# Order of the opening work and of the first tick in a gated cross-attention block

### What is the reference?

```python
def block(x, ctx, pos, mask, g_xattn, g_ffn, Wq, Wk, Wv, Wo, A_w, B_w, Wq_w, keys):
    n = layernorm(x)                              # 32 x 64 tokens of 512
    q, k, v = n @ Wq, ctx @ Wk, ctx @ Wv          # 32 query heads, 8 key/value heads of 128
    q, k = rope(q, pos), rope(k, pos)
    s = q @ k.T / sqrt(128)                       # inside each of the 32 sequences of 64
    a = softmax(where(mask == 0, -1e9, s)) @ v
    x = x + tanh(g_xattn) * (a @ Wo)
    n = layernorm(x)
    top, idx = top_k((n @ Wq_w.T) @ keys.T, 16)   # of 64 experts
    gate = scatter(softmax(top), idx)
    z = (n @ A_w.T) * repeat(gate, 8)
    return x + tanh(g_ffn) * 2 * (z @ B_w.T)
```

### What was edited?

Each pair of token tiles gets a semaphore of its own, and the statistics wait for the pair that they read. On POOL the inverse root of the first variance stands ahead of the low part of the first key/value weights. On DVE the low part of the first context piece moves behind the first two normalisations, and that of the second piece behind the fourth; the low part of the first query weights moves behind all four token tiles. In the first tick the copy of the transposed probabilities stands ahead of the last two token tiles, on PE and on ACT, and ACT makes the high parts of the third and fourth context pieces after the copies of the attention output. Nothing that is computed changes.

```diff
-        x_landed = [sem(f"x_landed{i}") for i in range(GROUPS)]
+        x_landed = [sem(f"x_landed{i}") for i in range(2 * GROUPS)]
...
-                    sp.dma_start(resid[:, 2 * i:2 * i + 2, :], x[:, 2 * i:2 * i + 2, :]).then_inc(x_landed[group], 16)
+                    sp.dma_start(resid[:, 2 * i:2 * i + 2, :], x[:, 2 * i:2 * i + 2, :]).then_inc(x_landed[i], 16)
...
             gather(0, 0)
+            inverse_root(0)
             wkv_part(1)
-            inverse_root(0)
...
# scalar engine, iteration
-                    if first and half == 0 and s == 0:
-                        piece_part(0, 2)
-                        piece_part(0, 3)
...
-                    if turning and tables is None:
+                    start = first and half == 0 and s == 0
+                    if turning and tables is None and not start:
                         turned_hi(turning[0], turning[1])
                         turned_hi(turning[0], turning[1] + 1)
...
                     nc.scalar.copy(prob_t[:, :], soft_ps[:, :]).then_inc(probs_copied, 1)
-                    if tables is not None:
+                    if tables is not None or start:
                         turned_hi(turning[0], turning[1])
                         turned_hi(turning[0], turning[1] + 1)
...
                         nc.scalar.copy(o_hi_v[pair][:, b], attn_v[b]).then_inc(o_hi_ready, 1)
+                    if start:
+                        piece_part(0, 2)
+                        piece_part(0, 3)
...
# vector engine, group_stats
                 for t in range(GT):
+                    if j < GROUPS and t % 2 == 0:
+                        dve.wait_ge(x_landed[2 * j + t // 2], 16)
                     nc.vector.bn_stats(stats[:, t, :], tokens_of(j, t)).then_inc(stats_ready, 1)
...
# vector engine, opening
             moments(0)
-            first_piece_lo(0)
+            dve.wait_ge(tanh_ready, 1)
+            nc.vector.tensor_scalar(gate_gain[:, 2:3], gate_gain[:, 1:2], FFN_SCALE, None, ALU.mult).then_inc(gain_ready, 1)
             normalise(0, 0)
             normalise(0, 1)
-            first_piece_lo(1)
-            dve.wait_ge(tanh_ready, 1)
-            nc.vector.tensor_scalar(gate_gain[:, 2:3], gate_gain[:, 1:2], FFN_SCALE, None, ALU.mult).then_inc(gain_ready, 1)
+            first_piece_lo(0)
             token_lo(0, 0)
             normalise(0, 2)
             token_lo(0, 1)
             normalise(0, 3)
+            first_piece_lo(1)
+            token_lo(0, 2)
+            token_lo(0, 3)
             dve.wait_ge(wq_hi_ready[0], 1)
             nc.vector.tensor_tensor(flat3(wq_lo[:, 0]), first_wq[0], flat3(wq_hi[:, 0]).bitcast(F32),
                                     ALU.subtract).then_inc(wq_lo_ready[0], 1)
-            token_lo(0, 2)
-            token_lo(0, 3)
...
# tensor engine, iteration
-                    elif turning:
-                        turn_tile(turning[0], turning[1], None if start else n)
-                        turn_tile(turning[0], turning[1] + 1, None if start else n)
+                    elif turning and not start:
+                        turn_tile(turning[0], turning[1], n)
+                        turn_tile(turning[0], turning[1] + 1, n)
...
                     done.then_inc(probs_turned, 1)
+                    if start and s == 0:
+                        turn_tile(turning[0], turning[1], None)
+                        turn_tile(turning[0], turning[1] + 1, None)
```

More of the change, by code:

```diff
@@ L721, in group_stats @@
                 dve.wait_ge(var_ready, j)
-                if j < GROUPS:
-                    dve.wait_ge(x_landed[j], 32)
-                elif j < 4:
+                if GROUPS <= j < 4:
                     dve.wait_ge(x_rest_landed, 16)
-                else:
+                elif j >= 4:
                     dve.wait_ge(y_added, [KVH * TILES, KVH * TILES, NIT * TILES - GT, NIT * TILES][j - 4])
                 for t in range(GT):
+                    if j < GROUPS and t % 2 == 0:
+                        dve.wait_ge(x_landed[2 * j + t // 2], 16)
                     nc.vector.bn_stats(stats[:, t, :], tokens_of(j, t)).then_inc(stats_ready, 1)
```

### Where does the old version spend its time?

The page is one execution under the profiler, slowest core; times in us unless marked ns, Lnnn a source line. Parts: engine busy times, 40 slices in busy tenths (PEclk is TensorE's granted clock), DMA queues, the critical chain, the costliest instruction groups (busy, mean ns, idle before and its releaser), DMA issues.

```text
span 1229.0 us, 21538 instructions
## 1 busy us (share of the span) xinstructions
PE 1205.4 (98%) x7984; PEld 991.3 (81%) x7984; DVE 753.9 (61%) x1329; ACT 483.7 (39%) x767; POOL 471.3 (38%) x278
## 2 busy tenths in 40 slices
PE   5899999999999999999999999999999999999998
PEld 4788888888888888888888888888888888888877
DVE  6867555655555656567665565655565555776654
ACT  4543434343443434355433444343434343431110
POOL 6542435343343424375343434243534334521000
PEclk9999999999999999999999999999999999999999
DMA  7410201011010101122111101010101111100001
GB/s 243 153 53 18 70 17 57 28 34 51 34 51 20 65 0 68 35 83 84 41 52 35 53 17 53 15 68 17 67 19 34 51 34 51 33 29 18 35 35 52
DMA packets 19354, 60.69 MB, mean 49 GB/s; under 512 B 2544, under 2 KB 2672, under 8 KB 19184
## 3 DMA queue, kind: packets, MB, share of 16 engines
q1 hardware_dynamic: 18080, 57.43, 13.5%
q0 software_dynamic: 768, 2.10, 0.6%
q10 hardware_dynamic: 464, 0.60, 0.1%
HBM read 55.92 MB, written 4.19 MB: 49 GB/s over the span
## 4 chain that ended last, share of the span: by engine, by line
PE 97%; DVE 1%; ACT 1%; DMA 1%; POOL 0%; issue 0%; SPq 0%; DVEq 0%; ACTq 0%
PE proj_ps L1057 17%; PE proj_ps L1059 16%; PE proj_ps L1058 16%; PE y_ps L1057 11%; PE y_ps L1059 11%; PE y_ps L1058 11%; PE soft_ps L1248 6%; PE attn_ps L1313 6%; PE soft_ps L1290 2%; PE soft_ps L1136 1%; PE attn_ps L1073 1%; PE soft_ps L1199 1%; DMA resid<-x_dram 1%; PE proj_ps L1177 0%; ACT x_hi L543 0%
## 5 line engine op out<-in xcount | busy, mean ns | idle before, releaser
L437 POOL TENSOR_TENSOR swapped<-swapped,sin_t 128x512 f32<-128x512 f32 x160 | 237.3, 1483 | 601.6 <-ACT swapped L574 599.8
L1057 PE MATMUL proj_ps<-x_hi,wq_hi 128*128 128x512 f32 x512 | 211.3, 413 | 0.0
L1057 PE MATMUL y_ps<-wo_hi,o_hi 128*128 128x512 f32 x512 | 202.8, 396 | 0.0
L1059 PE MATMUL proj_ps<-x_hi,wq_lo 128*128 128x512 f32 x512 | 201.4, 393 | 0.0
L1058 PE MATMUL proj_ps<-x_lo,wq_hi 128*128 128x512 f32 x512 | 200.1, 391 | 0.0
L1059 PE MATMUL y_ps<-wo_hi,o_lo 128*128 128x512 f32 x512 | 199.8, 390 | 0.0
L1058 PE MATMUL y_ps<-wo_lo,o_hi 128*128 128x512 f32 x512 | 199.7, 390 | 0.0
L806 DVE SCALAR_TENSOR_TENSOR resid<-y_ps,gate_gain,resid 128x512 f32<-128x512 f32 x128 | 95.7, 748 | 148.4 <-PE y_ps L1059 148.4
L668 ACT CAST o_hi<-attn_ps 128x512 fp32r<-128x512 f32 x128 | 68.7, 588 | 280.2 <-PE attn_ps L1313 280.2
L895 DVE TENSOR_TENSOR soft<-soft_ps,mask_bias 128x512 f32<-128x512 f32 x64 | 44.3, 692 | 163.5 <-PE soft_ps L1248 163.3
L794 DVE TENSOR_TENSOR q_rot<-proj_ps,swapped 128x512 f32<-128x512 f32 x128 | 87.9, 687 | 86.9 <-POOL swapped L437 74.8
(11 more groups left out here) (128 smaller groups left out, 1873.2 us busy)
## 6 DMA issues: line engine op xcount, KB each, us to landing
raw<-wo_dram SPq DMA_DIRECT2D x32, 512.0 KB, 3.5
raw<-wq_dram SPq DMA_DIRECT2D x30, 512.0 KB, 3.2
raw<-wkv_dram SPq DMA_DIRECT2D x15, 512.0 KB, 3.2
raw<-ctx_t_dram SPq DMA_DIRECT2D x8, 512.0 KB, 6.8
out_dram<-q_rot SPq DMA_DIRECT2D x16, 256.0 KB, 2.0
resid<-x_dram SPq DMA_DIRECT2D x4, 512.0 KB, 9.1
resid<-x_dram SPq DMA_DIRECT2D x1, 2048.0 KB, 10.2
raw<-a_t_dram SPq DMA_DIRECT2D x2, 512.0 KB, 3.5
```

Source lines behind the costliest of these rows:

```text
L437: nc.gpsimd.tensor_tensor(swapped[:, u % 2, :], swapped[:, u % 2, :], sin_t[:, g * GROUP:(g + 1) * GROUP], ALU.mult).then_inc(sin_done, 1)
L1057: nc.tensor.matmul(ps, l_hi, r_hi, start=begin and i == 0, stop=False)
L1059: done = nc.tensor.matmul(ps, l_lo, r_hi, start=False, stop=end and i == len(parts) - 1)
```

### How fast was the old version?

| what | us |
|---|---|
| time, median of three (1230.2 to 1231.0) | 1230.66 |
| profiled execution, its own time | 1230.82 |
| its span in the trace | 1229.0 |
| PE busy | 1205.4 (98%) |
| DVE busy | 753.9 (61%) |
| ACT busy | 483.7 (39%) |
| POOL busy | 471.3 (38%) |

### Did it help?

The kernel needs nearly the same time, 0.29% less.

The changed kernel took 1227.77 us (median of 14 runs, 1226.63 to 1228.23), against 1230.90 us (14 runs, 1230.18 to 1232.44) for the kernel before. The medians are 3.1 us apart and the means 3.6 us (1231.02 and 1227.47); the ratio over all runs is 0.9971, 95% interval 0.9963 to 0.9979. The changed kernel's runs lie on two levels, five at 1226.6 to 1226.9 us and nine at 1227.5 to 1228.2, and its median is on the upper one. The profiled execution is the fastest of its 14: 1226.63 us, span 1224.8 us. So its trace shows 4.2 us of gain in the span, and 1.1 us of that isn't there in the median.

What follows compares the result with a forecast made beforehand. PE was taken to bound the kernel (98% busy). About 3.9 us from the first tick and 0.3 us from the opening summed to 4.2 us, so 1226.4 us, 8 in 10 between 1223.8 and 1229.2.

Steps and rivals of the forecast that it cites:

- The tick: First tick, copy of the probabilities put first: about 3.0 us of waiting and 0.9 us of clock, together about 3.9 us.
- 3.0 us of waiting and slow scores: First tick: attention products near 42.75 instead of 45.64 us, next projection near 45.6 instead of 48.6, about 3.0 us won.
- the clock behind: PE clock of 0.86 and 0.95 after the idle stretch: 1.7 us lost, about 0.9 of it after the products.
- The context low parts: Low parts of context pieces three and four on POOL: 2 to 3 us later, still just ahead of the key projection.
- The opening: Before the first tick: first normalisation 2 to 3 us sooner, DVE up to 2.35 us of waiting; 0.3 us kept.
- the first context low part: DVE's opening: POOL's 2.35 us weight instruction falls on it and the normalisations, which seem to exclude that instruction.

Runs made afterwards that it cites:

- TensorE started early: The changed kernel with 34 more transposes of the unit matrix on PE ahead of its first token tile: 1227.43 us, ratio 0.9975.

### Why the prediction came out as it did

The time fell by 3.1 us, to 1227.77 us. The main cause is the first tick: ScalarE no longer makes two context casts (1.99 us) and two token casts ahead of the copy of the probabilities for which TensorE waits. With the tick's part of the change alone the kernel took 1227.20 us against 1230.63 us, and from the first scores to the end of the execution the four traces with that part need 1194.4 to 1194.6 us, where the two with the old order of the tick need 1198.1.

**The tick, forecast as 3.9 us, measured as 3.6.** It was said that the attention products would start right behind a copy at 42.1 us, that the rotated query and the token low parts would then each hold TensorE up for a moment, as they did (0.56, 0.37 and 0.24 us in place of one wait of 3.42), and that 3.0 us of waiting and slow scores would go, with 0.9 us more from the clock behind. In the traces the second tick's first projection starts 15.91 us after the first scores before (48.63 - 32.72) and 12.99 us after (45.11 - 32.12): 2.9 us. The other 0.7 us are three matmuls at half clock that now run at full clock; this is the term put at 0.9 us. It was sized as the clock missing in two windows (1.7 us) less what the slow scores take of it, and the granted clock was indeed at 0.50 from 47 to 50 us; but the scores, made of 64-column matmuls, took 1.97 us instead of 1.15 there and not twice as long, and in all the lowered clock cost 1.4 us. The parts are told apart by two runs: with the context casts moved alone 2.9 us of the 3.6 were won; with the wait left as it was but filled with useless matmuls, which keeps the clock at 1.00, 1.4. So 1.4 us of the 3.6 are clock and 2.2 are waiting.

**The context low parts, forecast as 2 to 3 us later and still in time, were in time.** They end at 50.7 us on GpSimd, and TensorE takes up the key projection that reads them at 50.7 us and waits for nothing.

**The opening, forecast as 0.3 us of gain, is the step that failed.** It was what would be left of a first normalisation 2 to 3 us sooner after up to 2.35 us of waiting for GpSimd's weight instruction. That much was put rightly: the root and the sum of the means shorten (1.97 to 1.05 us, 1.23 to 0.17 us), the first normalisation starts 2.7 to 3.4 us sooner in four traces, and then the weight instruction makes VectorE's two normalisations take 3.03 us instead of 1.00; the first context low part behind them, of which the same was feared, took 1.21 us as before. The Trainium skill ("SBUF — State Buffer", section "Who interferes with whom") says that a VectorE instruction in a two-port mode, or one with two inputs in SBUF while GpSimd reads SBUF, shares a pair of ports with GpSimd, that whichever issues first holds it for the whole instruction, and that "Issue order, not op shape, decides who blocks". The trace agrees, GpSimd's instruction having started 0.05 us earlier. What was missed lies further on: the low part of the first query weights was moved behind the last two token tiles, and so one of the second group's 128x4 instructions and the first mask start just behind a product with the sine on GpSimd, and wait it out (1.26 and 1.36 us instead of 0.16 and 0.42). The forecast put nothing for this. From the first query projection to the first scores the new opening needs 10.8 us where the old one needs 10.2; with that one instruction put back it is 10.2 again, and the kernel took 1227.19 us. That 0.6 us takes back what is won ahead of the first query projection, 0.6 to 0.9 us between traces in which TensorE speeds up about equally soon. With the opening's part alone the kernel took 1231.64 us against 1230.63 us, ratio 1.0006 (0.9997 to 1.0015): a gain of 0.4 us at most, and perhaps a loss.

Whole executions say the same, less sharply. Take from a kernel's median the time that its own trace has from the first scores to the end (the profiled execution's time less the start of the first scores), and what is left is the start of the first scores in a middling run. It comes to 32.5 to 32.8 us with the old opening (six medians, of four kernels), to 33.3 with the change, 33.6 with the opening alone, 33.0 with the change and TensorE started early, and 32.7 with the query weights put back. With means in place of medians it is 32.6 to 32.9 with the old opening and 33.0 with the change. So no gain of the opening shows in whole executions: in the changed kernel it comes out as a cost of 0.5 us or a little more by the medians and of 0.4 us at most by the means, and alone as a cost of 0.6 to 1.0 us. That 3.6 less 0.5 gives the 3.1 us between the medians follows from the way this is reckoned and is no second proof. The trace of the changed kernel alone would have told another story, as its opening gains 0.6 us there: it is the fastest of 14 runs, and one of the traces with the old opening differs from another by 1.3 us at that point.

**What stays open.** By the traces the new opening should break even (0.6 to 0.9 us won, 0.6 lost), and the whole executions put it at no gain or a loss; the difference isn't explained. With the query weights put back the first scores should come 0.6 to 0.9 us earlier than before, and the median shows nothing of it. Nor is it settled what puts the changed kernel's runs on two levels, 1226.6 to 1226.9 and 1227.5 to 1228.2 us: with TensorE at full speed from the first tile on, the runs still spread from 1226.9 to 1228.8 us. The kernel before has a spread of another kind: in 47 of its runs whose granted clock is on record, the 11 with a mean of 1.000 took 1229.1 to 1230.3 us and the four with 0.997 took 1232.4 to 1232.6. So the clock that it loses may differ from run to run, and the 1198.1 us from the first scores to the end, found in two traces, needn't hold for each run.

### What carries over to other kernels?

Where one engine's stream feeds the engine that bounds the kernel, put the copy that is waited for ahead of casts that nobody needs yet; and count the clock behind the wait too, as a wait may cost more than its length. When an instruction is moved on VectorE, look at what its followers will now stand beside on GpSimd, even the tiny ones: here one over 128x4 elements took 1.26 us instead of 0.16. Before a gain of half a microsecond is read from two traces, see where the profiled run lies among the others, and whether median and mean agree; and compare times between two events inside the trace, which here repeated within 0.15 us.

### What did the runs show of the hardware?

- TensorE starts at half speed, and how long that lasts differs from run to run of the same instructions. Its first 512-column matmuls start 0.43 us apart (the 1.2 GHz level) and later 0.23 us apart. With the old opening, TensorE's first work at 15.14 or 15.15 us, the first context matmul that runs the short way starts at 18.7 us in one trace, at 19.4 in another and at 21.0 in a third, behind three, four and six slow ones; with the new one at 17.3 us (first work at 13.79) and at 20.0 (14.16). The granted clock in the windows reads 1.00 all through, though the spacing is that of the lower level, so this slow start is seen in the matmuls' spacing only. The Trainium skill ("TensorE: Matmul & The Clock Gate", section "Part 1: The HAM clock gate") says that "the default state is throttled, and activity releases the throttle", and that the number of slow matmuls varies between runs; the trace agrees.
- With 3.42 us of idle time ahead of the attention products the granted clock still read 1.00 in the idle stretch, and then 0.50 (the 1.2 GHz level) from 47 to 50 us, behind the products; that is the 0.86 of the window from 41 to 49 us. The scores took 1.97 us. With 1.54 us and with 0.68 us of idle time it stayed at 1.00, and they took 1.15 us.
- The old opening hid when the tokens landed: in four traces the first statistics start between 7.95 and 8.29 us, and the first normalisation between 14.45 and 14.50 us, behind GpSimd's root. In the new one it starts at 11.07, 11.44, 11.59 and 11.74 us, 3.3 to 3.4 us behind the second pair's statistics, whenever these can start.
- VectorE's statistics weren't held by GpSimd's weight instruction, which started 1.34 us after the first of them: the four took 2.47 us beside it, and 2.46 us later, with GpSimd idle. The sum of the means behind them was held (1.23 us instead of 0.17).
